# Two batches run in a pipeline ahead of the routing, and W1 lies on 128 partitions in a ring of ten slots

### What does this kernel compute?

```python
h = tok(x)                                  # 2 x 256 image tokens of 192, from three levels
h = concat([h, txt], axis=1)                # 2 x 288 = 576 tokens of 192
h = h + attn_block(layernorm(h))            # the block below
h = h + moe(layernorm(h))

# attn_block: linear attention with 12 heads, then an MLP 192 -> 768 -> 192
qkv = layer_norm(x) @ qkv_w + qkv_b
q, k = elu(q) + 1, elu(k) + 1
kv = einsum('bhsd,bhse->bhde', k, v)
x = x + (einsum('bhde,bhsd,bhs->bhse', kv, q, z) @ proj_w + proj_b)
x = x + gelu(layer_norm(x) @ fc1_w + fc1_b) @ fc2_w + fc2_b

# moe: 32 experts, the best two of each token count
scores = softmax(xt @ gate_w.T); topk_w, topk_idx = top_k(scores, 2)
h = gelu(xt @ W1[e] + b1[e])                # 192 -> 512
h = gelu(h @ W2[e] + b2[e])                 # 512 -> 512
y = (h @ W3[e] + b3[e]) @ Wl[e] + bl[e]     # 512 -> 64 -> 192
y = (y[best two] * topk_w).sum()
```

### What was edited?

Ahead of the routing the stages are interleaved by batch: while one batch is in attention, the other's keys and values are computed, and the MLP of batch 0 runs beside the attention of batch 1. VectorE and GpSimd work in smaller shares; the two layer norms that follow one another use one power in place of two, a scaled copy moves to ScalarE, and several of TensorE's runs of filler matmuls go. W1 lies on 128 partitions: rows 0 to 127 with 512 columns, and rows 128 to 191 as two halves of 256 columns on the lower and the upper 64 partitions, so that an expert takes 2,816 numbers a partition in place of 3,072. The ring has ten slots, and ten experts are loaded ahead of the routing. b1 is no longer loaded with each expert but comes from a matmul of the owners with a bias table, which GpSimd now prepares for 1,088 columns in place of 576. An expert's load is seven DMAs in place of six.

```diff
 SLOTS = 128
 GROUP = 32
...
+SHARES = ((0, 2), (2, 3), (3, 5), (5, 6))
...
-FIRST, EARLY = 6, 9
-WBUF, WBUF_2 = FIRST + LANES - 1, 11
-W1_AT, W2_AT, EXPERT_N = 0, 2 * 512, 6 * 512
+SHARED = 11584
+FIRST, EARLY = 6, 10
+WBUF, WBUF_2 = FIRST + LANES, 11
+HALF = EHID // 2
+W1_N = EHID + HALF
+W1_AT, W2_AT, EXPERT_N = 0, W1_N, W1_N + 4 * EHID
 W3_AT, WL_AT, EXPERT_N2 = 0, 256, 256 + 192
 ARENA = WBUF * EXPERT_N + LANES * (EXPERT_N + EXPERT_N2)
+B3_AT, B1_AT, BIASES = EHID, EHID + BOT, EHID + BOT + EHID
...
 
             def into_2(p0, p1, at, n):
                 return ring_2[p0:p1, s2:s2 + 1, at:at + n]
-            sp.dma_start(into(0, DH, W1_AT, 2 * EHID), at("L0_ffn_W1").rearrange("o (p k) h -> p o (k h)", k=2)).then_inc(loaded, 16)
-            sp.dma_start(into(DH, DH + 1, W1_AT, 2 * EHID).rearrange("p o (k f) -> p (o k) f", k=2),
-                         at("L0_ffn_b1").unsqueeze(1).to_broadcast([1, 2, EHID])).then_inc(loaded, 16)
+            sp.dma_start(into(0, 128, W1_AT, EHID), at("L0_ffn_W1")[:, 0:128, :].rearrange("o p h -> p o h")).then_inc(loaded, 16)
+            for g in range(2):
+                sp.dma_start(into(g * EMB, (g + 1) * EMB, W1_AT + EHID, HALF),
+                             at("L0_ffn_W1")[:, 128:D, g * HALF:(g + 1) * HALF].rearrange("o p h -> p o h")).then_inc(loaded, 16)
...
-            def rstd(to, variance, eps, b):
-                c = slice(CPB * b, CPB * (b + 1))
-                link(pool.tensor_scalar(var_e[:, c], variance[:, c], eps, None, ALU.add))
-                return pool.tensor_tensor(to[:, c], var_e[:, c], minus_half[0:TC, c], ALU.pow)
-
+            def rstd(to, variance, first, end):
+                return pool.tensor_tensor(to[:, first:end], variance[:, first:end], minus_half[0:TC, first:end], ALU.pow)
+
+            pool.memset(xT[DH:DH + 1, 1, :], 1.0).then_inc(s_ones, 1)
             for b in range(NBATCH):
-                c = slice(CPB * b, CPB * (b + 1))
                 pool.wait_ge(s_st, b + 1)
-                link(rstd(r1, mv[:, :, 1], 1e-5, b))
-                link(pool.tensor_tensor(rt[:, c], r1[:, c], r1[:, c], ALU.mult))
-                link(pool.tensor_tensor(rt[:, c], rt[:, c], mv[:, c, 1], ALU.mult))
-                link(rstd(r2, rt, 1e-8, b))
-                link(pool.tensor_tensor(r12[:, c], r1[:, c], r2[:, c], ALU.mult))
-                pool.nop(nofuse=True).then_inc(s_r, 1)
-
-
-            for t in (oT, xT):
-                link(pool.memset(t[DH:DH + 1, 1, :], 1.0))
+                rstd(r12, var_e, CPB * b, CPB * (b + 1)).then_inc(s_r, 1)
+            pool.wait_ge(s_st, NBATCH + 1)
+            rstd(r1, rt, 0, NC).then_inc(s_r, 1)
+            link(pool.memset(oT[DH:DH + 1, 1, :], 1.0))
             link(pool.memset(bzT[BOT:BOT + 1, :], 1.0))
-            link(pool.memset(bxT[DH:DH + 1, 1, :], 1.0))
+            link(pool.memset(bxT[:, 1:3, :], 0.0))
             pool.memset(vt[:, :, :, DH:DH + 1], 1.0).then_inc(s_ones, 1)
-            for b in range(NBATCH):
-                pool.wait_ge(s_st, NBATCH + b + 1)
-                rstd(r1, mv[:, :, 1], 1e-8, b).then_inc(s_r, 1)
-
-            pool.wait_ge(s_bl, 16 * 6)
+            for i, (first, end) in enumerate(SHARES):
+                pool.wait_ge(s_st, NBATCH + 1 + i + 1)
+                rstd(r2, var_e, first, end).then_inc(s_r, 1)
+
+            pool.wait_ge(s_mw, 16 * 6)
+            pool.wait_ge(s_n, 2 * NC)
+            for c in range(NC):
...
+            for c in range(CPB):
+                rstd_last(c)
+            pool.wait_ge(s_bl, 16 * 9)
             link(pool.tensor_copy(eb_bf[:, :], eb[:, :]))
             link(pool.tensor_tensor(eb_rest[:, :], eb[:, :], eb_bf[:, :], ALU.subtract))
             link(pool.tensor_copy(eb_bf[E:2 * E, :], eb_rest[E:2 * E, :]))
...
+            elu_k(0)
+            dve.wait_ge(s_r, NBATCH + 1)
             for c in range(NC):
-                dve.wait_ge(s_pr, c + 1)
-                ins = dve.tensor_tensor(x2t[:, c, :], bank[c % 2][0:TC, 0:D], an[:, c, :], ALU.add)
-                ins.then_inc(s_x2r, 1)
-                if c + 3 < NC:
-                    inverted = invert(c + 3)
-                dve.wait_ge(s_x2r, c + 1)
-                done = count_up(dve.bn_stats(stats[:, c, :], x2t[:, c, :]))
-                if c + 3 < NC:
-                    divide(c + 3, inverted)
-                dve.wait_ge(s_dc, done)
-                ins = dve.bn_aggr(mv[:, c, :], stats[:, c, :])
-                if c % CPB == CPB - 1:
-                    ins.then_inc(s_st, 1)
-            for c in range(NC):
-                dve.wait_ge(s_r, NBATCH + c // CPB + 1)
-                normalise(norm, x2t, r1, c).then_inc(s_n, 1)
-            turned(4, 2)
+                normalise(an, h, r1, c).then_inc(s_an, 1)
+                if c % 2 == 1 and c < 4:
+                    elu_k(c // 2 + 1)
+            dve.wait_ge(s_an, NC)
+            dve.wait_ge(s_cst, 4)
+            elu_q(0)
+            elu_q(1)
+            mask_kv(0)
+            elu_q(2)
+            elu_q(3)
+            divide(0)
+            divide(1)
+            elu_k(3)
+            divide(2)
+            done = add_attention(0)
+            elu_k(4)
+            measure(0, done)
+            done = add_attention(1)
+            measure(1, done)
+            done = add_attention(2)
+            measure(2, done)
+            elu_k(5)
+            for c in range(CPB):
+                normalise_x2(c)
+            mask_kv(1)
+            for c in range(CPB, NC):
+                divide(c)
+            for c in range(CPB, NC):
+                measure(c, add_attention(c))
+            for c in range(CPB, NC):
+                normalise_x2(c)
...
-            for i in range(12):
-                b, f = i // 6, i % 6
-                act.wait_ge(s_f1, i + 1)
-                act.activation(h1T[:, f, b * NTOK:(b + 1) * NTOK], bank[4 + i % 4][:, 0:NTOK], ACT.Gelu,
-                               bias=fc1_b[:, f:f + 1]).then_inc(s_f1c, 1)
+            copy_turned_out(3)
+            copy_turned_out(4)
+            gelu_mlp(0, 0)
+            gelu_mlp(0, 1)
+            copy_turned_out(5)
+            for f in range(2, 6):
+                gelu_mlp(0, f)
+            scale_turned(4, 1, (6, 7), 2)
+            for f in range(6):
+                gelu_mlp(1, f)
...
-                act.copy(bxT[0:DH, :, :], x_at[0:DH, 0:2 * SLOTS].rearrange("p (k s) -> p k s", k=2)).then_inc(s_xc, 1)
+                act.copy(bxT[:, 0, :], x_at[:, 0:SLOTS])
+                for g in range(2):
+                    ins = act.copy(bxT[g * EMB:(g + 1) * EMB, 1 + g, :], x_at[0:EMB, SLOTS:2 * SLOTS])
+                ins.then_inc(s_xc, 1)
...
             def copy_w1(found, j):
-                return act.copy(work_w1[:, j, :, :].rearrange("p k f -> p (k f)"),
-                                ring[0:DH + 1, bass.ds(found[j], 1), W1_AT:W1_AT + 2 * EHID].rearrange("p o f -> p (o f)"))
...
+            keep_warm(8, 0)
+            turn_normed(0, 0, (0, 1))
+            pe.wait_ge(s_aw, 16 * 6)
+            pe.wait_ge(s_ones, 1)
+            keep_warm(4, 2)
+            pe.wait_ge(s_xT, 2)
+            keys_values(0)
+            keys_values(1)
+            turn_normed(0, 1, (2, 3))
+            keys_values(2)
+            queries(0)
+            pe.wait_ge(s_ones, 2)
+            sum_kv(0)
+            pe.wait_ge(s_xT, 4)
+            queries(1)
+            pe.wait_ge(s_kvc, 2)
+            pe.wait_ge(s_qc, 2)
+            attend(0)
+            attend(1)
+            keys_values(3)
+            turn_out(0)
+            turn_out(1)
+            attend(2)
+            keys_values(4)
+            pe.wait_ge(s_mw, 16 * 6)
+            pe.wait_ge(s_qc, 4)
+            project(0)
+            turn_out(2)
+            project(1)
+            project(2)
+            keys_values(5)
+            sum_kv(1)
+            turn_normed(NC, 0, (0, 1))
+            pe.wait_ge(s_kvc, 4)
+            attend(3)
+            attend(4)
+            pe.wait_ge(s_xT, 6)
+            mlp_in(0, 0)
+            turn_out(3)
+            turn_out(4)
+            attend(5)
+            mlp_in(0, 1)
+            project(3)
+            turn_out(5)
+            project(4)
+            mlp_in(0, 2)
+            project(5)
+            for f in range(3, 6):
+                mlp_in(0, f)
+            turn_normed(NC, 1, (6, 7))
+            for c in range(CPB):
+                mlp_out(c)
+            pe.wait_ge(s_xT, 8)
+            for f in range(6):
+                mlp_in(1, f)
+            for c in range(CPB):
+                turn_last(c)
+            mlp_out(3)
+            for c in range(CPB):
+                score(c)
+            mlp_out(4)
+            mlp_out(5)
+            turn_last(3)
+            turn_last(4)
+            score(3)
+            score(4)
+            turn_last(5)
+            score(5)
...
             def w1_block(b1):
+                pe.wait_ge(s_own, b1)
+                pe.nop(nofuse=True)
```

(213 more changed lines are left out.)

151 lines of the change are left out of this document (59 added, 92 removed).

### What does the profiler show before the change?

One profiled execution on the slowest core, in us unless ns is written; L12 is line 12 of the kernel. 1 busy time (PEld: TensorE's weight loads), 2 busy tenths in 40 slices (PEclk: granted clock), 3 DMA queues, 4 the chain that ended last, 5 costly groups with the idle time before them and its releaser, 6 DMA issues.

```text
span 313.5 us, 7721 instructions
## 1 busy us (share of the span) xinstructions
PE 243.7 (78%) x2155; PEld 148.4 (47%) x2155; DVE 196.4 (63%) x561; ACT 145.7 (46%) x260; POOL 117.8 (38%) x225
## 2 busy tenths in 40 slices
PE   1999996898989993278869998999898249969800
PEld 0876775567867993167322433343343004434300
DVE  5799444944750366787775787888686046768305
ACT  3558610231135102007483877888793086598100
POOL 8998008000395110078400544344245201444320
PEclk9999999998999998559995999999999959999965
DMA  2246209999689100011799999899999898997015
GB/s 25 21 95 172 68 2 268 359 319 344 209 263 304 61 2 0 0 47 41 230 285 286 284 285 298 263 301 292 296 306 275 253 318 290 296 327 229 13 51 143
DMA packets 29557, 62.08 MB, mean 198 GB/s; under 512 B 8912, under 2 KB 21376, under 8 KB 25440
## 3 DMA queue, kind: packets, MB, share of 16 engines
q1 hardware_dynamic: 24224, 55.19, 57.6%
q0 software_dynamic: 2816, 4.94, 6.0%
q10 hardware_dynamic: 2496, 1.72, 2.2%
HBM read 57.17 MB, written 4.67 MB: 197 GB/s over the span
## 4 chain that ended last, share of the span: by engine, by line
PE 39%; DVE 20%; DMA 17%; SPq 9%; issue 7%; POOL 3%; ACT 2%; DVEq 2%; ACTq 1%; POOLq 0%
DMA ring<-in_L_ffn_bl_dram 11%; PE bank L1448 5%; PE bank L1175 4%; PE bank L1362 4%; PE bank L1370 4%; DVE arena L603 3%; DMA bx<-expert_rows 3%; DVE arena L599 3%; PE bank L1302 2%; DVE arena L860 2%; PE bank L1202 2%; PE bank L1400 2%; SPq L298 2%; PE bank L1422 2%; SPq L336 2%
## 5 line engine op out<-in xcount | busy, mean ns | idle before, releaser
L1078 ACT COPY arena<-arena 97x1024 f32 x56 | 55.7, 1049 | 36.5 <-issue 18.4
L860 DVE COPY arena<-arena 128x1024 f32 x84 | 58.5, 764 | 8.8 <-SPq L333 7.6
L504 POOL COPY arena<-ring 65x192 f32 x56 | 31.6, 601 | 70.1 <-PE bank L1480 59.6
L1448 PE MATMUL bank<-arena,an_room 128*32 128x512 f32 x448 | 55.6, 616 | 0.7 <-DVE an_room L846 0.7
L1422 PE MATMUL bank<-arena,bxT 96*32 96x512 f32 (+1 forms) x224 | 28.5, 627 | 13.4 <-ACT arena L1078 13.4
L846 DVE COPY an_room<-bank 128x256 f32<-128x256 f32 x56 | 20.5, 415 | 19.5 <-PE bank L1430 17.6
L1202 PE MATMUL bank<-arena 128*128 128x192 f32 x84 | 21.1, 385 | 4.3 <-ACT arena L989 2.4
L516 POOL DMA_INDIRECT expert_answers<-by,answer_no x14 | 13.8, 987 | 27.3 <-ACT by L1099 21.7
L1175 PE MATMUL bank<-ident 128*128 128x128 f32 x176 | 24.0, 291 | 0.0
L1448 PEld LDWEIGHTS bank<-arena,an_room 128*32 128x32 f32 x448 | 12.5, 111 | 24.0 <-issue 22.5
L442 POOL TENSOR_SCALAR var_e<-mv 96x3 f32<-96x3 f32 x6 | 1.6, 262 | 59.1 <-DVE mv L710 27.5
(11 more groups left out here) (304 smaller groups left out, 450.6 us busy)
## 6 DMA issues: line engine op xcount, KB each, us to landing
arena<-in_L_ffn_W_dram SPq DMA_DIRECT2D x32, 1024.0 KB
arena<-in_L_ffn_W_dram SPq DMA_DIRECT2D x32, 384.0 KB
ring<-in_L_ffn_W_dram SPq DMA_DIRECT2D x32, 128.0 KB
expert_rows<-arena SPq DMA_DIRECT2D x1, 1920.0 KB, 8.4
ring<-in_L_ffn_Wl_dram SPq DMA_DIRECT2D x32, 48.0 KB
bx<-expert_rows ACTq DMA_DIRECT2D x13, 96.0 KB, 7.5
arena<-in_L_attn_fc_w_dram POOLq DMA_DIRECT2D x2, 576.0 KB, 5.3
arena<-in_L_ffn_b_dram SPq DMA_DIRECT2D x32, 4.0 KB
```

The costliest lines, as they stand in the source:

```text
L504: ins = pool.tensor_copy(work_wl[:, j, :], ring_2[0:BOT + 1, bass.ds(found[j], 1), WL_AT:WL_AT + D].rearrange("p o f -> p (o f)"))
L860: return dve.tensor_copy(work_w2[:, j, 2 * g:2 * g + 2, :].rearrange("p k f -> p (k f)"), ring[:, bass.ds(found[j], 1), W2_AT + g * 1024:W ...
L1078: return act.copy(work_w1[:, j, :, :].rearrange("p k f -> p (k f)"), ring[0:DH + 1, bass.ds(found[j], 1), W1_AT:W1_AT + 2 * EHID].rearrang ...
L1448: ins = pe.matmul(bank[1][lane(j), :], bh1T[:, k, lane(j)], work_w2[:, j, k, :], start=False, stop=(k == 3))
```

### How long did it take before?

| what | value |
|---|---|
| median of three runs | 314.58 us (313.13 to 315.94) |
| profiled execution, and its span | 315.37 us, 313.5 us |
| TensorE matmuls, busy | 243.7 us (78%) |
| VectorE / ScalarE / GpSimd, busy | 196.4 / 145.7 / 117.8 us |
| moved by DMA | 62.08 MB |
| DMA share, 95 to 110 us / 110 to 125 / 125 to 140 | 0.56 / 0.00 / 0.07 |
| DMA share, 165 to 240 us in three stretches | 0.99, 0.93, 0.98 |
| queries, 16 matmul pieces from 56.58 us | 4.10 us |
| keys and values, 24 from 60.68 us | 7.76 us |
| fc1, 48 from 89.57 us / fc2, 72 from 101.48 us | 11.91 / 11.72 us |

### Faster or slower?

The edit saved 3.3% of the run time.

The changed kernel takes 304.29 us (303.29 to 305.45, four runs), where the kernel before takes 314.77 (313.13 to 315.94). The ratio is 0.967, with an interval of 0.961 to 0.973; the forecast was 302 us with a range of 294 to 309, and its own sum gave 303.0. The experiments ran on two chips. On the first the kernel before scattered from 307.8 to 322.0 us, with a median of 314.99, and on the second, where the changed kernel was repeated (304.14 us), from 311.7 to 322.3, with a median of 315.54. Ratios to the kernel before leave out executions over 1.5% above the fastest of the same kernel, which count as slow: nine of its fifteen on the first chip. The other comparisons are by medians, and it is said where they go from one chip to the other.

The account below looks back on a forecast made before the run. The prediction took the expert weight loads behind the routing to set the pace. Its terms, 314.6 - 5.6 (one load less) - 9 (earlier start) + 2.5 (packets) + 0.5 (ends), gave 303.0; it predicted 302 us, range 294 to 309.

Parts of the forecast that it names:

- its own sum: Whole kernel: 314.6 - 5.6 - 9 + 2.5 + 0.5 = 303.0 us.
- what sets the end: From the routing on, weight loads set the pace; an earlier start and fewer experts in the train shorten the kernel.
- the routing comes earlier, by about 9 us: Before the routing: one power and interleaved batches start the load train earlier, -9 us, a guess within 5 to 13.
- one power in place of two at the start: Start of the kernel, before attention: one power in place of two should give 4 us.
- the overlap of the batches: Ahead of the routing: the other batch fills small matmuls and handovers, perhaps 5 us more.
- one load less behind the routing: Load train: with ten slots, 22 experts are left in place of 23, one step less, -5.6 us.
- the length of a step before: Load train of the kernel before: 22 steps in 123.73 us, 149.87 to 273.60, 5.62 us for one expert.
- what the new layout costs: W1 loads: 256 packets for an expert against about 98, 0.1 us a step, +2.5 us over the train.
- the clock: TensorE: its clock drops to half where the fillers went, +5 us, named only in the slower case.
- its strongest way to a slower kernel: Packets cost 44 ns each (+9.6 us), interleaving returns nothing, clock halves (+5 us): about 324 us; slower by over 1%, 0.04.

### Why was the prediction right in its sum, and where it was wrong?

The main cause of the measured gain is the earlier routing. The expert weights are loaded one after another behind the routing, and the last blocks of experts wait for that train. With the interleaving of the two batches alone, and the loads, ring and b1 of before, the kernel took 301.6 us. That is 0.968 of the kernel before on that chip (0.954 to 0.981, or 6 to 14 us less), and the whole change has 0.967. In its trace the train starts 10.4 us earlier, and the span is 13.2 us shorter.

The ring and W1 half of the change gave nothing on top. Its tenth slot is worth 7.0 us (311.2 us with nine of the ten slots used, 304.1 with ten), but its layout of W1 costs 9.6 us (311.2 us against the 301.6 of the pipeline alone, both with nine slots). The first of these differences goes from one chip to another; the kernel before had medians of 314.8, 315.0 and 315.5 us in the three sets of runs.

**Right: what sets the end.** The forecast read the end from the train of loads. In the traces of the kernel before and the changed one the train starts at 149.87 and 140.65 us (-9.2), the last wait of ScalarE for weights ends at 273.46 and 260.55 (the stretch between is 3.7 us shorter), and from there to the end pass 40.0 and 41.1 us (+1.0). That sums to the spans' difference, 313.5 to 301.6. The last two loads are no part of it: in both kernels they start after that wait, and nothing waits for them in the traces.

**Right in the total, by luck in its parts: the routing comes earlier, by about 9 us.** The forecast had 4 us from one power in place of two at the start, and perhaps 5 from the overlap of the batches. Measured were 9.2: 6.3 when the first large matmuls of the attention start (56.58 to 50.30), only 1.8 from there to the gate's logits (63.90 to 62.06 us), and 1.1 between the logits and the first load. The overlap was worth more, and a lower clock took it back: with fillers in one wait of TensorE the same stretch took 56.15 us.

**Right in kind: one load less behind the routing.** It was put at 5.6 us, and measured 7.0. It is one step of a train whose step was 6.15 us with nine slots, and about a microsecond more that no run explains and that is no larger than the spread of the runs (302.1 to 306.0 and 308.5 to 312.2 us).

**Wrong: the length of a step before.** The forecast took the load at 273.60 us for the last of the train. One more starts at 281.04, so that 123.73 us are 21 steps and not 22, and a step was 5.96 us over the whole train, not 5.62. The queue had been read only up to 280 us. That hid the second error: the changed kernel's step of 5.93 us looks like 0.3 us too much beside 5.62, and like no cost at all beside 5.96.

**Wrong: what the new layout costs, and why.** The forecast charged the added small packets with 0.1 us a step, 2.5 us in all, and put the seventh DMA's issue at nothing. The layout cost 0.44 us a step, 9.7 us over 22 steps, and not through packets. An expert now takes seven DMAs, SyncE issues them one after another, and it hardly waits for landed weights any more (0.5 us between 150 and 270 us, where it was 8.2). With the two halves of W1's last rows in one DMA, and the same bytes in packets of the same size, the kernel took 292.1 us in place of 304.1, and a step 5.45 us in place of 5.99. (That kernel's halves land on other partitions than the matmuls take them for; its amount of work is the same.) So the share of the DMA engines before, 0.93 and above, was no proof that they alone were the limit: SyncE's queue stood close behind, and one more issue made it the pace. The sum came out at 303.0 all the same, 1.3 us from the measured time, because the tenth slot gave 1.4 us more than was put down for it, and the interleaving, by the medians, 13.4 us in place of 9. That is luck, and not the working.

**Half right: the clock.** The forecast named a loss of 5 us where the fillers went, but only in its strongest way to a slower kernel; its sum had nothing for it. TensorE waits 1.5 us before the sums of keys and values of the second batch, and from 70 to 84 us its clock is 0.53 (0.88 in the kernel before), although it is busy all that time. With ten filler matmuls before these sums the clock stayed at 1.00, the logits came 5.2 us earlier, and the kernel took 300.0 us. The loss was real, and the pipeline gained in spite of it.

**Open.** With the same loads as before, the pipeline alone has steps of 5.71 us, and the kernel before 5.96. Where those 0.25 us went was not tried. Over 22 steps they are 5.5 us, and the kernel before, whose chain follows DMA landings of 8 us, scatters from 307.8 to 322.0 us on one chip, while the runs of each other kernel spread over at most 5.1 us. With one trace of it, 5.96 can be one case among several. Nor was a kernel run that loads the last rows of W1 with one DMA and also multiplies the right rows.

### What carries over to other kernels?

Where a queue streams many small loads, add up what the issuing engine spends for one item, its issues and the register work between them, and set that beside the transfer time: if the two are close, one DMA more for each item can cost its issue time, as it did here, though the bytes stay the same. Before a layout is split to save memory, look for a source order that still loads it in one DMA with many rows outermost, and for a layout of the other operand that fits it. And measure a period over the whole train, up to its last item.

### What did the runs show of the hardware?

- A DMA whose source had an outer dimension of two ran at about 52 GB/s with a DMA share of 0.1, once per expert. With the same bytes as 128 half rows the DMA share over 150 to 250 us was 0.89 and the rate 314 GB/s, in place of 0.74 and 240, and the kernel took 292.1 us against 326.7. The two kernels differ in that order alone, and ran on different chips.
- SyncE's queue shows 1.13 us for two DMAs onto 64 partitions each, with the gap between them (0.47 us for each), and 0.33 us for one onto 128 partitions.
- One wait of 1.5 us in a dense stretch was followed by some 13 us at the lower clock, with TensorE busy throughout; 2.4 us of fillers there were worth 4.1 us of the kernel's time, measured from one chip to another. In three other kernels with the same wait the clock over 70 to 84 us was 0.63 in place of 0.53. The Trainium skill, page "TensorE: Matmul & The Clock Gate", section "What's actually happening", says that throttling is the default and activity releases it. The trace agrees in that the clock stayed at 1.00 with the fillers, and differs in that a stretch with TensorE busy throughout stayed at 0.50 for some 13 us.
